# Filler matmuls moved from the first step of a gated scan to its later steps

## The diff under test

Of the 14 fillers of the first step six remain, all of 128 columns: three of 128 columns and five of 16 columns go. Nineteen fillers of 16 columns are added: one ahead of each `project_v(t)` with odd t from 11 to 27 (nine), and five ahead of `project_q(25)` and of `project_q(27)` (ten). TensorE's program is thus eight matmuls shorter behind the first step, and eleven longer from `project_q(27)` on; no other instruction changes.

```diff
-    WARM_X, WARM_GATE, WARM_SETUP, WARM_STEP, SMALL = 24, 4, 9, 1, 16
+    WARM_X, WARM_GATE, WARM_SETUP, WARM_STEP, SMALL = 24, 4, 6, 1, 16
+    QUIET_V, QUIET_Q = 11, 25
...
                 elif t >= 1 + PAIR:
                     pe.wait_ge(q_kept, t)
+                if QUIET_Q <= t < T - Q_LAG:
+                    keep_warm(5, bank[3][0:SMALL, 3 * P:4 * P], SMALL)
                 pe.matmul(ps, qk_sb[:, 0:D], x1T[:, t:t + steps, :], start=True, stop=True).then_inc(q_done, steps)
...
                 if t < T - V_LAG:
                     keep_warm(WARM_STEP, bank[5 - t % 2][:, 3 * P:4 * P])
+                if QUIET_V <= t < T - V_LAG and t % 2 == 1:
+                    keep_warm(1, bank[5 - t % 2][0:SMALL, 3 * P:4 * P], SMALL)
                 pe.matmul(v_place(t), x1T[:, t, :], wv_sb[:, D:2 * D + 1], start=True, stop=True
                           ).then_inc(v_done, 1)
...
                 if t == 0:
                     turn_x(PAIR)
                     keep_warm(WARM_SETUP, bank[3])
-                    keep_warm(5, bank[3][0:SMALL, :], SMALL)
```

## What the kernel has to compute

```python
# x (128, 32, 128), h0 = cond (128, 128), float32; batch B = 128, steps T = 32, width D = 128
def step(h, z_t):
    gate = sigmoid(h @ Wh.T + z_t @ Wz.T + b)
    h_new = tanh(h * (1 - alpha) + gate * z_t)
    return (h_new, h_new)
x = x + scan(step, h0, x)                 # 32 steps, one after the other
# then attention over the 32 steps of each batch row
A = softmax(Q2 @ K2.T * s) - a * softmax(Q1 @ K1.T * s)
x = x + A @ V                             # Q2, K2 from x; Q1, K1 from cond; V from both
```

## The kernel as it stood

| | |
|---|---|
| time, median of 3 runs | 80.88 us (79.29 to 81.27) |
| time of the profiled execution | 80.27 us |
| span in its profile | 78.5 us |
| PE busy | 72.1 us (92%), 988 matmuls |
| DVE busy | 55.2 us (70%) |
| ACT busy | 50.3 us (64%) |
| POOL busy | 37.3 us (48%) |
| granted clock of TensorE | 1.0 |
| idle before PE L690 (scores), put down to issue | 1.4 us, 2 times, the longest 1.1 us |
| queue 8, kind "instruction" | 8 packets, 0.13 MB |

### Its profile

How to read it: one execution, slowest core, us unless ns; L and a number is a source line. 1 busy time by engine, 2 the same in 40 slices (tenths; PEclk the granted TensorE clock), 3 DMA queues, 4 the chain that set the end, 5 groups by cost and what they waited for, 6 DMA issues and landing times.

```text
span 78.5 us, 2785 instructions
## 1 busy us (share of the span) xinstructions
PE 72.1 (92%) x988; PEld 63.4 (81%) x988; DVE 55.2 (70%) x266; ACT 50.3 (64%) x197; POOL 37.3 (48%) x93
## 2 busy tenths in 40 slices
PE   6999999999999999999999999999884989999920
PEld 6889999999999879899999899797563868687800
DVE  0275698988888998889998988888844787423230
ACT  4256687879889888799797897986822135430310
POOL 6903446456645575466456546645500598700000
PEclk9999999999999999999999999999999999999999
DMA  0569800113411611621521111111123100764575
GB/s 6 163 168 290 215 29 8 40 50 102 113 48 54 173 38 38 167 59 40 153 76 44 39 45 55 34 43 54 41 69 51 31 0 8 216 183 144 166 214 163
DMA packets 11583, 7.12 MB, mean 91 GB/s; under 512 B 1185, under 2 KB 10658, under 8 KB 11570
## 3 DMA queue, kind: packets, MB, share of 16 engines
q1 hardware_dynamic: 11330, 6.76, 31.0%
q0 software_dynamic: 96, 0.07, 0.6%
q10 hardware_dynamic: 144, 0.13, 0.5%
HBM read 2.76 MB, written 2.10 MB: 62 GB/s over the span
## 4 chain that ended last, share of the span: by engine, by line
PE 64%; DVE 15%; ACT 13%; issue 3%
PE bank L579 12%; PE bank L711 10%; PE bank L565 7%; PE bank L698 6%; PE bank L612 6%; DVE bank L430 6%; PE bank L544 6%; DVE gz L427 5%; PE bank L598 5%; ACT q_all L320 5%; ACT hT L313 5%; PE bank L690 4%; ACT bank L308 4%; PE bank L558 4%; DVE leak_h L422 2%
## 5 line engine op out<-in xcount | busy, mean ns | idle before, releaser
L579 PE MATMUL bank<-hT,WhT 128*128 128x64 f32 x124 | 25.2, 285 | 0.1
L265 POOL TENSOR_TENSOR x1T<-zT,hT 128x128 f32<-128x128 f32 x31 | 14.1, 454 | 18.9 <-ACT hT L313 18.8
L579 PEld LDWEIGHTS bank<-hT,WhT 128*128 128x128 f32 x124 | 18.5, 188 | 2.7 <-ACT hT L313 1.1
L427 DVE SCALAR_TENSOR_TENSOR gz<-bank,zT 128x64 f32<-128x64 f32 x64 | 14.3, 224 | 4.9 <-ACT bank L308 2.3
L313 ACT ACTIVATE hT<-bank 128x64 f32<-128x64 f32 x64 | 14.3, 223 | 5.3 <-DVE bank L430 4.8
L430 DVE TENSOR_TENSOR bank<-leak_h,gz 128x64 f32<-128x64 f32 x64 | 15.5, 242 | 2.2
L308 ACT ACTIVATE bank<-bank 128x64 f32<-128x64 f32 x64 | 13.4, 209 | 3.4 <-PE bank L579 2.1
L320 ACT ACTIVATE q_all<-bank,qk_sb 128x128 f32<-128x128 f32 x32 | 15.0, 476 | 0.3 <-PE bank L598 0.3
L260 POOL COPY x_by_group<-x1T 128x128 f32<-128x128 f32 x32 | 13.4, 417 | 2.9 <-DVE x1T L479 0.9
L612 PE MATMUL bank<-wv_sb,x1T 128*128 128x129 f32 x64 | 14.0, 301 | 0.2 <-DVE v_nat L440 0.2
L565 PE MATMUL bank<-zT,WzT 128*128 128x128 f32 x64 | 14.2, 303 | 0.0
(11 more groups left out here) (93 smaller groups left out, 80.2 us busy)
## 6 DMA issues: line engine op xcount, KB each, us to landing
v_rows<-v_nat SPq DMA_DIRECT2D x32, 64.0 KB
x_nat<-in_x_dram SPq DMA_DIRECT2D x7, 256.0 KB, 3.2
out_dram<-x_nat SPq DMA_DIRECT2D x7, 256.0 KB, 2.4
x_nat<-in_x_dram SPq DMA_DIRECT2D x2, 128.0 KB, 2.8
out_dram<-x_nat SPq DMA_DIRECT2D x2, 128.0 KB, 2.3
W_sb<-in_L_cond_W_dram ACTq DMA_DIRECT2D x1, 128.0 KB, 2.8
wq_sb<-in_L_cond_Wq_dram SPq DMA_DIRECT2D x2, 64.0 KB, 3.2
wk_sb<-in_L_cond_Wk_dram SPq DMA_DIRECT2D x2, 64.0 KB, 3.5
```

Source lines behind the costliest of these rows:

```text
L427: dve.scalar_tensor_tensor(out=half(gz, c), in0=ps_th[c], scalar=1.0, in1=half(zT[:, t, :], c), op0=ALU.add, op1=ALU.mult).then_inc(gz_rea ...
L579: pe.matmul(of_step(ps_u[c], t), WhT[:, :], half(last, c), start=False, stop=True, skip_group_check=True).then_inc(u_ready[c], 1)
```

## On the chip

New time over old: 1.0148, so slower.

The changed kernel takes 81.35 us (median of 12 runs, 80.42 to 82.94) against 80.56 us before, 0.8 us more. The ratio is 1.0148 with a 95% interval of 1.0088 to 1.0209, which is slower by about 1.2 us. The profiled execution took 80.92 us, with a span of 79.0 us (80.27 and 78.5 us before), so the two traces show some 0.6 us of the loss.

The account below looks back on a forecast made before the run. The prediction took TensorE to lead the last-ending chain from the scores on, with the scan closely balanced between engines. Its terms, -1.05 - 0.1 + 0.2 = -0.95 us, gave 79.9 us, range 78.7 to 81.0.

Parts of the forecast that it names:

- The step that failed: Nine fillers ahead of the values in the scan: at most 0.04 us each, of which 0.2 us was counted.
- the scan's balance between the engines: In the scan: closely balanced between the engines, given as the reason to count 0.2 us for the nine fillers.
- The stall in the scores: Second group of scores: TensorE waits 1.05 us for its next code block; eleven more matmuls ahead should make this vanish.
- a fixed delay of 4.6 us: Code for the scores' block arrives 4.6 us after the earlier border, by 58.9 us, ahead of the border at 59.4 us.
- The second stall: Fourth group of scores: the 0.35 us stall stays, as the block needs 3.45 us and holds about 3.1 us of work.
- The shorter first step: Fillers of the first step: about 0.38 us of their 0.73 us goes, but only 0.1 us was counted as gain.
- The fillers at the queries: Ten fillers ahead of late query projections: they sit where the turning of x has ended; no cost in the sum.
- strongest way to a slower time: A scan border where code comes late, or the second stall growing to the first's size, plus 0.4 us late fillers: 81.4 us.

## Looking back

### Why the prediction was wrong: the price of a single narrow filler

The kernel became slower: 81.35 us against 80.56 us by the medians, and a ratio of 1.0148, where 79.9 us was forecast.

**The main cause.** Nine fillers with 16 columns of weights were put, one by one, among matmuls whose weights are 128 columns wide, in a scan where TensorE had hardly any time to spare. Each makes the weight load wait: it starts 0.20 us behind the load before it, where a load of 128 columns starts 0.06 us behind. The stretch of the scan from 25.5 us to the first score grew from 31.99 to 33.51 us, 1.52 us, and a pair of steps from 3.03 to 3.22 us; that outweighs the 1.25 us that the change saved behind it. Without the nine fillers that stretch took 32.01 us. With the same nine at full width it took 32.08 us and the kernel 79.38 us, ratio 0.986 to the kernel before. With wide weights and only 16 moving columns it took 32.09 us (79.48 us, ratio 0.9892); with narrow weights and 128 moving columns 33.89 us (ratio 1.0119). So neither the number of the fillers nor the columns they move cost the time: the change of the weights' width did.

The Trainium skill says, in "TensorEngine Tiling (Array Packing)", section Key Properties: "Changing tiling mode (not just tile) drains the TensorE". The traces agree as far as they go: 0.20 us to the narrow load against 0.06 us between equal ones, and nine narrow fillers in a row for 0.39 us against 1.8 us for nine single ones. That the array is drained in that time isn't seen in any of them, nor that loads of 16 and of 128 columns count as two of its modes.

**The step that failed.** The forecast counted at most 0.04 us for each of the nine, 0.2 us in all; measured were (33.51 - 32.01) / 9 = 0.17 us each and 1.50 us in all. For the 0.04 us it named no row. The only narrow fillers of the kernel before were five in a row, behind nine full ones; the 14 took 0.73 us, which leaves them (0.73 - 9 x 0.06) / 5 = 0.04 us each. Such a row pays for the change of width once, and a single narrow filler pays it whole. The forecast counted on the scan's balance between the engines to take in part of the cost; of nine times 0.20 us, 1.50 us came through. The kernel before showed the price elsewhere, and it wasn't read. Its weight loads, where the scores (32 columns wide) follow the residual's transposes (128 columns):

```profile
61.89 0.65 PEld L690 LDWEIGHTS bank<-x_by_group,q_all 128*32 128x32 f32 x64 [0.17 <-issue]
...
63.17 0.42 PEld L690 LDWEIGHTS bank<-x_by_group,q_all 128*32 128x32 f32 x36 [0.16 <-issue]
```

Before each of the two groups the weight loads stood idle for 0.16 to 0.17 us with no releaser, where the form changes from 128\*128 to 128\*32.

**The stall in the scores: right in what it is and where it went, wrong in the delay.** The forecast read a stall of 1.05 us inside the second group of scores as TensorE waiting for its next block of code, and expected it to vanish when eleven more matmuls ahead of it move the border, the place in the program where that block begins. It vanished in the changed kernel, and the stretch from the first score to the first output fell from 6.93 to 5.68 us. That it is a border of code is shown by its place: with two matmuls more ahead of it the two stalls stood at the 46th and 34th matmul of their groups instead of the 48th and 36th, and with eleven more the second stood at the 25th. And it is shown by the packets of the instruction queue: eleven stalls in eight traces ended 1.29 to 1.58 us behind the end of one. But the forecast gave the code a fixed delay of 4.6 us from the border before it, by which any kernel with the eleven matmuls should lose the whole stall. With the eleven added at the program's start, and the scan as long as before, 0.34 us of it was left, and with the nine narrow fillers gathered in one place 0.63 us. The packet started 0.72 us after the first score in the kernel before, and in the kernels with the border moved anywhere from 0.09 us after it to 3.69 us ahead of it. In the changed kernel it was 3.47 us ahead. That the stall went whole there is in part luck. The Trainium skill says in "Runtime: NRT & Kernel Launch", section Instruction fetch mechanics, that code comes in blocks of 256 instructions; the trace agrees, with 128 matmuls and their 128 loads between two stalls, and 8 packets with 0.13 MB in the instruction queue. The same section calls the cost of crossing a border mostly hidden; here 1.05 us were not. The measurement decides.

**How much the border is worth alone: only partly settled.** With eleven fillers added ahead of everything, and the scan untouched, the kernel ran at a ratio of 0.9922 (0.9874 to 0.997), 0.6 us instead of the 1.05 us that the stall measures; its trace still had 0.34 us of the stall. With the nine narrow fillers gathered in one place, and the same border, the kernel had no gain (ratio 1.0002). In the three kernels with nine fillers of another shape spread over the scan the stall was gone, whether the scan took 32.1 us or 33.9 us, so a longer scan isn't what removes it. Whether the code arrives at other times from execution to execution or by what lies ahead isn't shown.

**The second stall, and the start: right here.** A stall of 0.35 us in the fourth group was forecast to stay, and measured 0.36 us. The reason given, that a block needs a fixed 3.45 us and holds 3.1 us of work, holds only roughly: with the nine fillers at full width 0.28 us were left, and with them in one place 0.65 us. The shorter first step was counted at 0.1 us, and about 0.17 us came of it in this trace.

**The fillers at the queries: right.** Five in a row, ahead of two query projections, late in the scan: without the nine others, the stretch up to the scores took 32.01 us against 31.99.

**The sum.** In the two traces, up to the last copy of the outputs: 1.52 us in the scan from 25.5 us on, 0.18 us ahead of it, -1.25 us in the scores, 0.12 us in the outputs (10.70 against 10.58 us), together +0.57 us; the measured copies start at 75.59 and 75.02 us. The forecast's strongest way to a slower time named the late fillers with 0.4 us, too small by a factor of nearly four, and joined them to a stall that comes or grows elsewhere, which didn't happen. Its 81.4 us lies next to the measured 81.35 us by luck.

### What to carry to other kernels

When an instruction is added only to fill or to shift code, give it the weights' width of its neighbours: here a full filler cost 0.06 us between matmuls and a narrow one 0.20 us. Take the price of one instruction from a place where it stands as it will stand, alone or in a row, and look in the profile for idle time of the weight loads where the form of the matmuls changes. Where a stall with no releaser stands 128 matmuls from another, try to move it with matmuls at the start of the program, where nothing waits for them, and measure what is left of it: here a moved stall was 0, 0.34 or 0.63 us long.

### What the runs showed of the hardware

A weight load of 16 columns behind one of 128 started 0.20 to 0.21 us behind it instead of 0.06 us, with 16 and with 128 moving columns alike; after narrow loads the next wide one came 0.11 us (16 moving columns) or 0.15 us (128) after the narrow load's start. A matmul of 128 rows with 128 columns of weights and 16 moving columns took a slot of 0.03 us (46.16 to 46.19 us). A wait for code of 1.05 us inside the scores moved by as many matmuls as were added ahead of it, also when they were added at the very start of the program, where the trace showed 0.34 us of it left. TensorE resumed 1.29 to 1.58 us behind the end of the 16 KB packet of the instruction queue.
